# Values' products behind a head's opening turns, v's turns ahead of them, and a second bank for y's turns

**Profiler page.** The page is one execution under the profiler, slowest core; times in us unless marked ns, Lnnn a source line. Parts: engine busy times, 40 slices in busy tenths (PEclk is TensorE's granted clock), DMA queues, the critical chain, the costliest instruction groups (busy, mean ns, idle before and its releaser), DMA issues.

```text
span 1528.0 us, 24293 instructions
## 1 busy us (share of the span) xinstructions
PE 1506.2 (99%) x8336; PEld 1103.9 (72%) x8336; DVE 667.6 (44%) x1435; ACT 663.7 (43%) x1367; POOL 350.7 (23%) x250
## 2 busy tenths in 40 slices
PE   7999999999999999999999999999999999999998
PEld 5788888888887788888888885544468844444786
DVE  5767777777774638722233564321210042121012
ACT  5677777787885333223235432311123322111332
POOL 5455455454662333444100000000000000000000
PEclk9999999999999999999999999999999999999999
DMA  8456465464663423232233331222222314222122
GB/s 268 130 145 168 106 159 150 124 172 116 175 192 128 162 83 97 83 124 96 83 97 87 87 89 56 83 82 70 82 59 72 90 56 151 69 82 82 49 76 97
DMA packets 67511, 167.12 MB, mean 109 GB/s; under 512 B 9968, under 2 KB 9968, under 8 KB 67440
## 3 DMA queue, kind: packets, MB, share of 16 engines
q1 hardware_dynamic: 67440, 166.18, 36.9%
HBM read 124.19 MB, written 8.39 MB: 87 GB/s over the span
## 4 chain that ended last, share of the span: by engine, by line
PE 96%; DVE 1%; ACT 1%; issue 1%; DMA 0%; POOL 0%; DVEq 0%; POOLq 0%
PE bank L1673 25%; PE bank L608 19%; PE bank L1084 15%; PE bank L1717 12%; PE bank L1384 11%; PE bank L629 5%; PE bank L693 3%; PE bank L619 3%; PE bank L1729 1%; PE bank L1402 0%; PE bank L658 0%; PE bank L1098 0%; PE bank L671 0%; PE bank L1106 0%; ACT probs L429 0%
## 5 line engine op out<-in xcount | busy, mean ns | idle before, releaser
L1673 PE MATMUL bank<-x2t_hi,gu 128*128 128x512 f16 x896 | 339.6, 379 | 0.0
L1673 PE MATMUL bank<-x2t_lo,gu 128*128 128x512 f16 x896 | 339.6, 379 | 0.0
L608 PE MATMUL bank<-t_hi,w_hi 128*128 128x512 f32 x432 | 185.3, 429 | 8.1 <-DVE t_lo L484 8.1
L608 PE MATMUL bank<-t_lo,w_hi 128*128 128x512 f32 x432 | 171.0, 396 | 0.0
L608 PE MATMUL bank<-t_hi,w_lo 128*128 128x512 f32 x432 | 170.4, 394 | 0.0
L287 POOL TENSOR_TENSOR w_lo<-w_raw,w_hi 128x1024 fp32r<-128x1024 f32 x53 | 127.8, 2412 | 169.0 <-ACT w_hi L341 169.0
L1673 PEld LDWEIGHTS bank<-x2t_hi,gu 128*128 128x128 f16 x896 | 87.7, 98 | 105.5 <-issue 0.5
L1673 PEld LDWEIGHTS bank<-x2t_lo,gu 128*128 128x128 f16 x896 | 87.7, 98 | 105.0
L1717 PE MATMUL bank<-wd,h_hi 128*128 128x512 f32 x416 | 162.2, 390 | 0.0
L1717 PE MATMUL bank<-wd,h_lo 128*128 128x512 f32 x416 | 161.9, 389 | 0.0
L1583 DVE SCALAR_TENSOR_TENSOR gated<-bank,gated 128x512 f32<-128x512 f32 x56 | 38.7, 692 | 245.4 <-PE bank L1673 245.4
(11 more groups left out here) (147 smaller groups left out, 2532.4 us busy)
## 6 DMA issues: line engine op xcount, KB each, us to landing
stack<-qk SPq DMA_DIRECT2D x256, 128.0 KB, 2.4
gu<-in_gate_up SPq DMA_DIRECT2D x56, 512.0 KB, 3.5
w_raw<-in_wqkv SPq DMA_DIRECT2D x48, 512.0 KB, 4.8
dw_raw<-in_dense SPq DMA_DIRECT2D x42, 512.0 KB, 3.4
ctx_raw<-in_ctx SPq DMA_DIRECT2D x64, 256.0 KB, 2.7
wd_raw<-in_down SPq DMA_DIRECT2D x56, 256.0 KB, 2.7
x_raw<-in_x_t SPq DMA_DIRECT2D x16, 256.0 KB, 4.2
att_t_scratch<-att_t SPq DMA_DIRECT2D x16, 256.0 KB, 5.0
```

The costliest lines, as they stand in the source:

```text
L608: last = nc.tensor.matmul(proj[(par + kind) % 2][:, :], w_half[a][:, kind, c, :], x_half[b][:, batch, c, :], start=(n % (3 * C) == 0), sto ...
L1673: last = nc.tensor.matmul(bank[:, :], gu[:, p, g, c, :], x2t_half[half][:, b, c, :], start=(c == 0 and half == HI), stop=(c == C - 1 and h ...
```

**Old kernel.**

- time, median of 3 runs: 1531.86 us (1531.54 to 1532.88)
- profiled execution: own time, span: 1529.79 us, 1528.0 us
- busy: TensorE, VectorE, ScalarE, GpSimd: 1506.2, 667.6, 663.7, 350.7 us
- granted TensorE clock, mean: 0.999
- TensorE busy from 60 to 300 us, from 300 to 530 us: 240.00, 227.27 us
- TensorE waiting for a probability, pt_lo or score buffer: 0.6, 0.6 and 3.4 us in all
- TensorE waiting for the sum that frees `y_ps` (L1098): 2.3 us, once
- start of a projection's matmul to the next: mostly, behind eight turns: 0.23, 0.32 us

**Task.**

```python
# x: (2, 512, 1024); ctx_4096: (2, 1024, 1024); all fp32 but the fp16 weights of the feed-forward
def _L0_attn_ref(x, w_qkv, b_qkv, w_out, b_out):            # 32 heads of 32
    qkv = jnp.einsum('bsd,od->bso', x, w_qkv) + b_qkv
    q, k, v = jnp.split(qkv, 3, axis=-1)
    ...
    scores = jnp.einsum('bqhd,bkhd->bhqk', q, k) * scale
    scores = scores + alibi[None, :, None, :]
    scores = jnp.where(causal[None, None, :, :], scores, jnp.float32(-1000000000.0))
    attn = jax.nn.softmax(scores, axis=-1)
    out = jnp.einsum('bhqk,bkhd->bqhd', attn, v).reshape(B, S, D)
    return jnp.einsum('bsd,od->bso', out, w_out) + b_out
...
    x = _layernorm(x + _L0_attn_ref(x, ...), axis=-1)
    x = _layernorm(x + _L0_xattn_ref(x, ctx_4096, ...), axis=-1)
    x = _layernorm(x + _L0_ffn_ref(x, ...), axis=-1)
```

**Patch.** In the tensor program of the attention stage the values' products move from the end of a quarter to directly behind the opening turns, and v's turns (j = 0) from behind three projection matmuls to directly ahead of the opening turns. The list `AT_ONCE` is empty, so `flip_bank(j, k)` is `flip[k]` as before. In the dense stage y's turns alternate between two banks, and VectorE's splits of the attention's result and additions of y are interleaved.

```diff
@@ attention: tensor
-        def flip_piece(h, slot, k):
+        def flip_piece(h, j, k):
...
-            wait(pe, pt_done, h * 3 + (1 if k == 2 else 0))
+            wait(pe, pt_done, h * 3 + (1 if k == 2 and j not in AT_ONCE else 0))
...
-                if flips:
-                    flip_piece(h - 1, (j - 1) % 2, 0)
-                    flip_piece(h - 1, (j - 1) % 2, 1)
-                if not (isinstance(s, int) and s == 1 and j == 0):
-                    project_next(3)
                 if j == 0 and has(s, -1):
 
                     pe.wait_ge(v_t_done, s)
...
                     last.then_inc(v_flipped, 1)
-                if scores:
-                    score_piece(h, j, 1 - par, 2)
-                if not (isinstance(s, int) and s == 1 and j == 0):
-                    project_next(3)
                 if flips:
-                    flip_piece(h - 1, (j - 1) % 2, 2)
-                project_next(6)
+                    flip_piece(h - 1, j, 0)
+                    flip_piece(h - 1, j, 1)
...
                 if has(s, -1 if j >= 2 else -2):
...
                     last.then_inc(o_done, 1)
+                if not (isinstance(s, int) and s == 1 and j == 0):
+                    project_next(3)
+                if scores:
+                    score_piece(h, j, 1 - par, 2)
+                if not (isinstance(s, int) and s == 1 and j == 0):
+                    project_next(3)
+                if flips and j not in AT_ONCE:
+                    flip_piece(h - 1, j, 2)
+                project_next(6)
@@ dense
-    y_ps = banks[4]
+    y_ps = [banks[4], banks[5]]
@@ dense: vector
-        for n in range(AR):
-            split_a(n)
-        for n in range(3):
+        split_a(0)
+        split_a(1)
+        add_y(0, 0, 0)
+        split_a(2)
+        add_y(0, 1, 1)
+        split_a(3)
+        add_y(0, 2, 2)
+        split_a(AR)
+        add_y(0, 3, 3)
+        split_a(AR + 1)
+        add_y(0, 4, 4)
+        split_a(AR + 2)
+        add_y(0, 5, 5)
+        split_a(AR + 3)
+        for n in range(EARLY, C):
             add_y(0, n, n)
...
-        split_a(AR)
-        split_a(AR + 1)
-        for n in range(3, EARLY):
-            add_y(0, n, n)
-        split_a(AR + 2)
-        split_a(AR + 3)
-        for n in range(EARLY, C):
-            add_y(0, n, n)
@@ dense: tensor, flip_y
-            wait(pe, y_added, w)
+            wait(pe, y_added, w - 1)
...
-                last = nc.tensor.transpose(y_ps[:, P * t:P * t + P], source, ident)
+                last = nc.tensor.transpose(y_ps[p][:, P * t:P * t + P], source, ident)
```

More of the change, by code:

```diff
@@ L207, in attention, with flip_bank @@
     misc = banks[7]
+    AT_ONCE = ()
+    def flip_bank(j, k):
+        return misc if k == 2 and j in AT_ONCE else flip[k]
     o_parts = o_ps[:, 0:TB * VP * HD].rearrange("p (b x c) -> p b c x", b=TB, x=VP)
@@ L397, in step @@
                             wait(act, o_done, h - 1)
-                        nc.scalar.activation(pt_half[HI][:, (j - 1) % 2, lo:hi], flip[k][:, 0:hi - lo],
+                        nc.scalar.activation(pt_half[HI][:, (j - 1) % 2, lo:hi], flip_bank(j, k)[:, 0:hi - lo],
                                              ACT.Copy, scale=PROB_UP).then_inc(pt_hi_done, 1)
@@ L516, in pt_lo @@
             dve.wait_ge(pt_hi_done, h * 3 + k + 1)
-            nc.vector.scalar_tensor_tensor(out=pt_half[LO][:, (j - 1) % 2, lo:hi], in0=flip[k][:, 0:hi - lo],
+            nc.vector.scalar_tensor_tensor(out=pt_half[LO][:, (j - 1) % 2, lo:hi], in0=flip_bank(j, k)[:, 0:hi - lo],
                                            scalar=PROB_UP, in1=pt_half[HI][:, (j - 1) % 2, lo:hi],
@@ L621, in score_piece @@
             last.then_inc(scored, 1)
-        def flip_piece(h, slot, k):
+        def flip_piece(h, j, k):
             if k == 0:
                 pe.wait_ge(exp_done, h + 1)
-            wait(pe, pt_done, h * 3 + (1 if k == 2 else 0))
+            wait(pe, pt_done, h * 3 + (1 if k == 2 and j not in AT_ONCE else 0))
             lo, hi = PIECE_AT[k]
             for col in range(lo, hi, P):
-                last = nc.tensor.transpose(flip[k][:, col - lo:col - lo + P], probs[:, slot, col:col + P], ident)
+                last = nc.tensor.transpose(flip_bank(j, k)[:, col - lo:col - lo + P],
+                                           probs[:, (j - 1) % 2, col:col + P], ident)
             last.then_inc(flipped, 1)
@@ L672, in step @@
                     last.then_inc(v_flipped, 1)
-                if scores:
-                    score_piece(h, j, 1 - par, 2)
-                if not (isinstance(s, int) and s == 1 and j == 0):
-                    project_next(3)
                 if flips:
-                    flip_piece(h - 1, (j - 1) % 2, 2)
-                project_next(6)
+                    flip_piece(h - 1, j, 0)
+                    flip_piece(h - 1, j, 1)
+                    if j in AT_ONCE:
+                        if j == 1:
+                            pe.wait_ge(v_rest_done, s)
+                        flip_piece(h - 1, j, 2)
                 if has(s, -1 if j >= 2 else -2):
@@ L971, in add_y @@
             cols = resid[:, b * TB:b * TB + TB, resid_cols(n)]
-            nc.vector.tensor_tensor(cols, y_ps[:, :].rearrange("p (t c) -> p t c", t=TB), cols, ALU.add).then_inc(y_added, 1)
+            nc.vector.tensor_tensor(cols, y_ps[w % 2][:, :].rearrange("p (t c) -> p t c", t=TB), cols, ALU.add).then_inc(y_added, 1)
         def block_lo(q, n, p):
```

**Outcome.** Change in run time: +1.9%.

The changed kernel takes 1560.79 us (median of 5 runs, 1559.51 to 1561.18) against 1531.86 us before: a ratio of 1.0186, 95% interval 1.0175 to 1.0197, 28.9 us slower.

The account below looks back on a forecast made before the run. TensorE was taken to bound the attention stage. Waits adding 27 us less 8 us given back were said to leave about 18 us, of which 16 were taken: 1548 us against 1531.86 us before, range 1527 to 1561 us.

Parts of the forecast that it names:

- Wait of v's turns: Start of a unit: ScalarE's chain ends 4.50 us behind the third turn, v's turns due at 3.62; TensorE waits 0.9 us.
- Wait of the fourth quarter's opening turns: Quarter before v's turns: ScalarE's chain takes 4.49 us, opening turns move up to 4.03 us; TensorE waits 0.5 us.
- The other two quarters: Remaining quarters of a unit: 0.4 us together, since the next head's biases start later behind v's third part.
- Sum added: Attention stage: waits of 1.8 us in each of some 15 units, 27 us added.
- the dense part: Dense stage: about 2 us given back of the 2.3 us wait for the single y bank.
- Given back: Savings from fewer matmul shape changes, v's turns standing with the others, and the y bank: together 8 us.
- fewer changes between short and long matmuls: Attention stage on TensorE: 0.05 to 0.09 us saved a head, 3 to 6 us over 64 heads.
- The 1.4 us for v's turns beside the others: Attention stage on TensorE: 1.4 us given back because v's turns stand with the other turns.
- The strongest other way: ScalarE's chain runs ahead, waits vanish, 8 us saving stays: about 1524 us; chance 0.2 for faster by over 0.2%.

**Why the prediction was right, and which of its terms were mis-sized.**

The main cause of the 28.9 us is that moving the values' products took 0.73 us of TensorE's work out of the stretch between a head's third turn (the transposes of the third piece of its probabilities) and the next head's opening turns (those of the first two pieces). ScalarE's chain in that stretch, from copying out the third piece's high half through a weight split and four exponentials to v's eviction, did not get shorter, and TensorE now waits for its end. With the products put back alone the kernel took 1533.45 us, with ScalarE's two weight splits in the chain cut to an eighth 1537.79 us, against 1560.79 us for the whole change. The same short splits with TensorE's old order gained only 2.2 us (1526.21 against 1528.39 us), so it is the chain and not the saved work that counts. With short splits the new order stays 11.6 us slower than the old (1537.79 against 1526.21 us): that part is made of what the shorter chain leaves of the waits (3.1 us for v's eviction), of the second and third quarters of a unit, and of costs between kinds of matmuls, and it was not taken apart by a run of its own.

- **What bounds it.** I said that TensorE bounds the attention stage and the others matter only where it waits. Held: the span rose by 31 us, the waits of TensorE for ScalarE's exponentials and v's eviction are 22.8 us of it as listed (0.6 before), and shown busy time, behind a wait partly restart cost, rose by 9.
- **Wait of v's turns, 0.9 us a unit.** Measured 13.8 us in 15 waits. The distances were right almost to the digit: chain 4.51 us (4.50 foreseen), turns due 3.49 us behind the third turn (3.62 foreseen; 0.08 us of the difference are the scores at a quarter's start, 0.46 us to the next matmul instead of 0.54). The turns started 1.07 us after they were due, and the quarter grew by 1.11 us.
- **Wait of the fourth quarter's opening turns, 0.5 us.** Listed at 0.45 us, but the quarter grew by 0.62 us. Moving one split of ScalarE's behind the exponentials took 0.67 us out of this quarter and 6.8 us out of the time.
- **The other two quarters, 0.4 us together.** They grew by 0.07 and 0.29 us. The cause I gave, later biases behind v's third part, fits the trace for the 0.29 us: in the second quarter VectorE now waits 2.66 us for the bias (1.35 to 1.44 before), and ScalarE's exponentials there start late, at VectorE's release and not at TensorE's (first and last row below), so the third quarter's opening turns come late. No run took this wait away, so it is argued and not shown; the shorter splits left these quarters as they were (6.79 and 7.01 us). In the second quarter, with its 0.07 us, it is rather ScalarE's chain again: the exponentials end at 219.22, and the opening turns, due at 219.23, start at 219.28.

VectorE and GpSimd in the changed kernel, then ScalarE's first exponential behind that bias:

```profile
220.10 0.69 DVE L514 CUSTOM_DVE_ANT_0 probs<-bank,bias_tile 128x512 f32<-128x512 f32 x1 [2.66 <-POOL bias_tile L305]
```

```profile
217.12 1.16 POOL L326 TENSOR_TENSOR v<-v_rest,v 128x512 bf16<-128x512 f32 x1 [1.72 <-ACT v L458]
218.24 1.03 POOL L301 TENSOR_TENSOR bias_tile<-consts 128x512 f32<-128x512 f32 x1
219.36 0.46 POOL L305 TENSOR_TENSOR bias_tile<-bias_tile,consts 128x128 f32<-128x128 f32 x1
```

```profile
223.92 0.72 ACT L435 ACTIVATE probs<-probs,neg_top 128x512 f32<-128x512 f32 x1 [0.62 <-DVE neg_top L580]
```

- **Sum added, 27 us: mis-sized.** In the attention stage a unit grew by 2.10 us and not 1.8, over the foreseen 15 units 29.8 us, and 2.0 us came on top that I hadn't thought of: a single wait of 2.16 us in the first unit for VectorE's sum that frees the products' bank, behind which the granted clock was 0.50 for some 3 us. The attention's order alone costs 32.4 us, with what it gives back already taken off (1560.79 against 1528.39 us with the old order and the dense part kept).
- **Given back, 8 us: the term that failed.** I took 3 to 6 us for fewer changes between short and long matmuls, from 0.05 to 0.09 us a head. Where nothing waits a quarter did become shorter, by 0.05 us (7.11 against 7.16). But eight turns behind a wait take 0.93 us to the products, and 0.87 without one, so a wait costs about 0.06 us beyond itself, and that ate the gain in the quarters that wait. The 1.4 us for v's turns beside the others (0.09 us a unit) did not come either: the third piece's scores behind them did start the next matmul 0.09 us earlier (0.11 instead of 0.20 us), but the four turns take 0.44 us ahead of the opening turns where they took 0.35 us ahead of the scores, and 0.49 behind a wait. With v's turns alone moved ahead the kernel was 5.1 us slower than with the old order. Only the dense part came, 2 to 5 us where I had 2.

v's turns and what follows them, before, where nothing waits:

```profile
227.66 0.60 PE L671 MATMUL bank<-consts,v_t 128*128 128x128 f32 x4
228.01 0.36 PE L619 MATMUL bank<-stack 128*128 128x256 f32 x1
228.21 0.40 PE L608 MATMUL bank<-t_hi,w_hi 128*128 128x512 f32 x1
```

- **The strongest other way**, ScalarE running ahead of what I read, did not happen: after each third turn it starts at that turn's release (idle 1.88 us ahead of it).

So the direction and the mechanism of the waits were right, and the sizes were not: the change came out at 28.9 us against 16, and 1560.79 us lies only 0.2 us inside the upper end of the range (1561), which is luck. The 12.8 us above the 1548 us forecast come about as follows. Inside the attention stage I had 27 us added less 6 given back, 21 us, and it cost 32.4: 11.4 us. The dense part gave 3.5 us where I had 2: 1.5 us the other way. And I took 16 us where 27 less 8 is 19 (the prediction says about 18): 3 us. (The terms are rounded, and 1528.39 us was measured beside another series of the kernel before, so the 32.4 is good to about 1 us.)

Two rules of the Trainium skill bear on this. PSUM — Partial Sum Buffer, Engine vs sequencer instructions, says that ScalarE's queue is strictly first in, first out; moving one split behind the exponentials, with no other edit, gave 6.8 us, which agrees. The Trainium skill's TensorE: Matmul & The Clock Gate, Step-by-step: what each phase is for, says that the loads of stationary operands are pulled ahead of running matmuls. The trace agrees between projections (the last one's load starts at 210.54, its matmul at 210.76) and shows where it ends: behind v's wait the load and its matmul are both shown from 212.06. Weight loads of the changed kernel, last projection and v's turns:

```profile
210.54 0.19 PEld L614 LDWEIGHTS bank<-t_hi,w_lo 128*128 128x128 f32 x1
212.06 0.42 PEld L674 LDWEIGHTS bank<-consts,v_t 128*128 128x128 f32 x4 [1.33 <-ACT v_t L384]
```

**What to carry to other kernels.**

Before work is moved on a busy engine, measure for each thing that it waits for the distance from what starts the other engine's chain to where its end is needed, and the length of that chain: slack is lost by what leaves that stretch, even where the busy engine does the same work. Here 0.73 us taken out of a stretch with 0.3 to 0.5 us of slack cost 25 us over 64 heads (1553.71 us with the products moved and v's turns in their old place, 1528.39 us with neither moved), while the profile before showed 0.6 us of waits for the exponentials. Where two needs are served by one queue in order, curing the later one uncovers the earlier: putting v's turns back brought 7.1 us and not the 13.8 us that the list of waits gave them.

**What the runs showed of the hardware.**

A wait on TensorE costs slightly more than its idle time. Eight 128x128 fp32 turns ahead of the same products took 0.87 us to the next matmul in a running stream (with the weight split behind the exponentials, at 203.26) and 0.93 us behind a wait for their stationary operand (in the changed kernel, at 204.26). Four turns ahead of other turns took 0.44 and 0.49 us. v's turns, listed as waiting 0.90 us, started 1.07 us after they were due. What follows counts too: without a wait, four turns took 0.35 us ahead of scores, and eight took 0.79 us ahead of a projection against 0.87 ahead of the products.

An fp32 stationary operand of 128 columns loads in 0.19 us and an fp16 one in 0.10 us (changed kernel, projections and products). After TensorE's two waits of 0.88 and 2.16 us within 4 us in the first unit, its granted clock was 0.50 from 55 to 58 us.
